# Mixture of experts behind attention: 39 blocks of 128 slots for 23 of 256, and weights converted to bf16 in DRAM ahead of the expert stage

### What does this kernel compute?

```python
xn = _layernorm(x, axis=-1)
x = x + _L0_attn_ref(xn, qkv_w, qkv_b, proj_w, proj_b) + _L0_ffn_ref(xn, gate_w, gate_b, w1, b1, w2, b2)
...
qkv = jnp.einsum('bsd,ed->bse', x, qkv_w) + qkv_b
scores = jnp.einsum('bhqe,bhke->bhqk', q, k) * scale
attn = jax.nn.softmax(scores, axis=-1)
out = jnp.einsum('bhqk,bhke->bhqe', attn, v)
out = jnp.einsum('bsd,ed->bse', out, proj_w) + proj_b
...
gate_logits = x @ gate_w + gate_b
topk_vals, topk_idx = jax.lax.top_k(gate_logits, K)
topk_w = jax.nn.softmax(topk_vals, axis=-1)
comb = jnp.sum(onehot * topk_w[..., None], axis=2)
h = jax.nn.gelu(jnp.einsum('btd,edf->ebtf', x, w1) + b1[:, None, None, :], approximate=False)
y = jnp.einsum('ebtf,efd->ebtd', h, w2) + b2[:, None, None, :]
output = jnp.einsum('ebtd,bte->btd', y, comb)
```

### What was edited?

Blocks have 128 slots, and there are 39 of them. Sixteen chunks per block stay; a chunk's f1 is now 16 matmuls of 128 columns into two halves of one accumulator, and its two Gelus cover 128 columns each. Two chunks keep even and odd buffers and the f32 fetch; the other fourteen are read from new bf16 tensors in DRAM, two chunks by one DMA. Fourteen DMAs from DRAM to DRAM fill those tensors: four issued before the dispatch of the tokens, ten after it. The block's output has two accumulators that take turns, and VectorE evicts both. The negated maxima are transposed into partitions 64 and 0 of PSUM and copied from there by ScalarE and VectorE into q's extra row; 256 small DMAs are gone.

```diff
-BT = 256
+BT = 128
 NB = 2 * S // BT + E - 1
-NALT = 4
-LAG = 4
...
+NALT = 2
+NPAIR = (NCK - NALT) // 2
+LAG = 3
...
+    d_wp = [nc.dram_tensor(f"wp_{i}", [E * 128, 8192], F32, kind="ExternalInput").ap() for i in range(NPAIR)]
...
+    d_ws = [nc.dram_tensor(f"ws{i}", [E * 128, 8192], BF16).ap() for i in range(NPAIR)]
...
+    mqbf = [sb(f"mqbf{i}", [128, 4 * 65], BF16) for i in range(2)]
...
+    wpair = [at(f"wpair{i}", [128, 8192], BF16, (16, 113, 81, 32, 48, 65, 97)[i] * K) for i in range(NPAIR)]
...
-        for k in range(32):
-            q, c = divmod(k, 4)
-            if k in (0, 4, 8):
-                e.wait_ge(sm["memset"], 8 + k)
-            e.wait_ge(sm["mq_ev"], k + 1)
-            for row, h in ((q0[q % 3][64:65, :], 0), (q1[q % 3][0:1, :], 1)):
-                for t in range(4):
-                    e.dma_start(row[:, c * QC + t * 128:c * QC + (t + 1) * 128],
-                                mqT[k % 2][4 * h + t:4 * h + t + 1, :]).then_inc(s_mq[c], 16)
-            if k == 0:
-                load_wqk(4)
-            if k in (3, 7, 11):
-                load_wqk(5 + (k - 3) // 4)
-            if k == 24:
-                for i in range(4):
-                    load_proj(i)
-        for i in range(4, 8):
+        for q in range(4, 8):
...
-            e.transpose(Mb[0:8, 0:128], mqbf[k % 2][:, :], ident).then_inc(sm["mq_tr"])
+            for t in range(4):
+                ins = e.transpose(Mb[0:65, t * 128:(t + 1) * 128], mqbf[k % 2][:, t * 65:(t + 1) * 65], ident)
+            ins.then_inc(sm["mq_tr"])
...
-                e.wait_ge(s_mq[qc], 128 * (q + 1))
+                e.wait_ge(sm["mq_ev0"], 4 * q + qc + 1)
+                e.wait_ge(sm["mq_ev1"], 4 * q + qc + 1)
...
+        transpose_block(0)
+        for s in range(NB * NCK + LAG):
+            if s < NB * NCK:
+                b, c = divmod(s, NCK)
+                if c == 0:
+                    e.wait_ge(sm["xt_ev"], b + 1)
+                if c < NALT and b % 2 == 1:
+                    e.wait_ge(s_wodd[c], 32 * (b // 2 + 1))
+                elif c < NALT:
+                    e.wait_ge(s_w[c], 32 * (b // 2 + 1))
+                elif (c - NALT) % 2 == 0:
+                    e.wait_ge(s_wp[(c - NALT) // 2], 16 * (b + 1))
                 if s >= NF1:
-                    e.wait_ge(sm["gelu"], s - NF1 + 1)
-                for dt in range(ND):
-                    ins = e.matmul(f1[s % NF1],
-                                   chunk(b, ft // 2)[:, (ft % 2) * 1024 + dt * 128:(ft % 2) * 1024 + (dt + 1) * 128],
-                                   xT_r[b % 2][:, dt, :], start=(dt == 0), stop=(dt == ND - 1))
+                    e.wait_ge(sm["gelu"], 2 * (s - NF1) + 2)
+                for f in range(2):
+                    for dt in range(ND):
+                        ins = e.matmul(f1[s % NF1][:, f * BT:(f + 1) * BT],
+                                       chunk(b, c)[:, f * 1024 + dt * 128:f * 1024 + (dt + 1) * 128],
+                                       xT[b % 2][:, dt * 128:(dt + 1) * 128], start=(dt == 0), stop=(dt == ND - 1))
                 ins.then_inc(sm["f1_mm"])
-                if ft in (16, 20) and b + 1 < NB:
-                    transpose_tile(2 * (b + 1) + (ft - 16) // 4)
+                if c == 8 and b + 1 < NB:
+                    transpose_block(b + 1)
             if s >= LAG:
-                b, ft = divmod(s - LAG, NFT)
-                e.wait_ge(sm["gelu"], s - LAG + 1)
-                if ft == 0 and b >= 1:
-                    e.wait_ge(sm["ev_dve"], b)
-                    e.wait_ge(sm["ev_act"], b)
-                w2 = 2048 + (ft % 2) * 1024
-                for tk in range(2):
+                b, c = divmod(s - LAG, NCK)
+                e.wait_ge(sm["gelu"], 2 * (s - LAG) + 2)
+                if c == 0 and b >= 2:
+                    e.wait_ge(sm["y_ev"], b - 1)
+                for f in range(2):
+                    w2 = 2048 + f * 1024
                     for hh in range(2):
-                        ins = e.matmul(half(2 + tk, hh), hb[(s - LAG) % NHB][:, tk * 128:(tk + 1) * 128],
-                                       chunk(b, ft // 2)[:, w2 + hh * 512:w2 + hh * 512 + 512],
-                                       start=(ft == 0), stop=(ft == NFT - 1))
-                if ft % 2 == 1:
-                    ins.then_inc(sm["f2_mm"])
+                        ins = e.matmul(half(2 + b % 2, hh), hb[(s - LAG) % NHB][:, f * BT:(f + 1) * BT],
+                                       chunk(b, c)[:, w2 + hh * 512:w2 + hh * 512 + 512],
+                                       start=(c == 0 and f == 0), stop=(c == NCK - 1 and f == 1))
+                ins.then_inc(sm["f2_mm"])
 
...
+            e.activation(q0[k // 4 % 3][64:65, k % 4 * QC:(k % 4 + 1) * QC], Mb[64:65, 0:QC],
+                         AF.Identity, bias=0.0, scale=1.0).then_inc(sm["mq_ev0"])
...
+        e.wait_ge(sm["b1"], 16 * NB)
+        for s in range(NB * NCK):
+            e.wait_ge(sm["f1_mm"], s + 1)
+            for f in range(2):
+                e.activation(hb[s % NHB][:, f * BT:(f + 1) * BT], f1[s % NF1][:, f * BT:(f + 1) * BT], AF.Gelu,
+                             bias=b1k[:, 2 * s + f:2 * s + f + 1], scale=1.0).then_inc(sm["gelu"])
...
+        def mq_row(k):
+
+            if k in (0, 4, 8):
+                e.wait_ge(sm["memset"], 10 + k)
+            e.wait_ge(sm["mq_tr"], k + 1)
+            e.tensor_copy(q1[k // 4 % 3][0:1, k % 4 * QC:(k % 4 + 1) * QC], Mb[0:1, 0:QC]).then_inc(sm["mq_ev1"])
...
+        def convert(i):
+
+            p, k = divmod(i, 2)
+            e.dma_start(d_ws[p][:, k * 4096:(k + 1) * 4096].rearrange("r (k n) -> r k n", k=2),
+                        d_wp[p][:, k * 4096:(k + 1) * 4096].rearrange("r (k n) -> r k n", k=2)
+                        ).then_inc(s_cv[p], 16)
+
+        for i in range(4):
+            convert(i)
...
+        for i in range(4, 2 * NPAIR):
+            convert(i)
         for b in range(NB):
-            e.wait_ge(sm["exp"], 144 + 3 * b)
...
+        def fetch_cast(b, c):
+            sem = s_wodd[c] if b % 2 == 1 else s_w[c]
+            for k in range(2):
+                e.indirect_dma_start(chunk(b, c)[:, k * 2048:(k + 1) * 2048], None, d_we[c][k],
+                                     bass.IndirectOffsetOnAxis(ap=nidx2[:, b:b + 1], axis=0),
+                                     bounds_check=last, oob_is_err=False).then_inc(sem, 16)
+
+        def fetch_pair(b, p):
+            e.indirect_dma_start(wpair[p][:, :], None, d_ws[p],
+                                 bass.IndirectOffsetOnAxis(ap=nidx[:, b:b + 1], axis=0),
+                                 bounds_check=last, oob_is_err=False).then_inc(s_wp[p], 16)
+
+
+        e.wait_ge(sm["qk_mm"], 64)
+        for c in range(NALT):
+            e.wait_ge(sm["exp"], 800 + 16 * c)
+            fetch_cast(0, c)
+        e.wait_ge(sm["s2_mm"], NU)
+        e.wait_ge(sm["av_mm"], NU)
+        for p in range(NPAIR - 2):
+            e.wait_ge(s_cv[p], 32)
+            fetch_pair(0, p)
+        e.wait_ge(sm["pj_mm"], NT)
+        for c in range(NALT // 2):
+            fetch_cast(1, c)
+        e.wait_ge(s_cv[NPAIR - 2], 32)
+        fetch_pair(0, NPAIR - 2)
+        for i in range(2):
+            e.wait_ge(s_x1[i], 16 * (NT // 2))
+        for c in range(NALT // 2, NALT):
+            fetch_cast(1, c)
+        e.wait_ge(s_cv[NPAIR - 1], 32)
+        fetch_pair(0, NPAIR - 1)
+
+        for b in range(1, NB):
+            for c in range(NALT):
+                if b + 1 < NB:
+                    e.wait_ge(sm["f2_mm"], NCK * (b - 1) + c + 1)
+                    fetch_cast(b + 1, c)
+            for p in range(NPAIR):
+                e.wait_ge(sm["f2_mm"], NCK * (b - 1) + NALT + 2 * p + 2)
+                fetch_pair(b, p)
```

More of the change, by code:

```diff
@@ L53, in build_program @@
     d_we = [[nc.dram_tensor(f"w{k + 1}_{c}", [E * 128, 2048], F32, kind="ExternalInput").ap()
-             for k in range(2)] for c in range(NCK)]
+             for k in range(2)] for c in range(NALT)]
+    d_wp = [nc.dram_tensor(f"wp_{i}", [E * 128, 8192], F32, kind="ExternalInput").ap() for i in range(NPAIR)]
     d_b2 = nc.dram_tensor("b2", [8, 1024], F32, kind="ExternalInput").ap()
@@ L71, in build_program @@
     ident, upper, ones128 = cbf[:, 0:128], cbf[:, 128:256], cbf[:, 256:384]
-    cf = sb("cf_sb", [128, 112], F32)
-    c_prio, c_low, c_step = cf[:, 0:8], cf[:, 8:72], cf[:, 72:80]
-    c_blk, c_row = cf[:, 80:80 + NB], cf[:, 104:105]
+    cf = sb("cf_sb", [128, 128], F32)
+    c_prio, c_low, c_step = cf[:, 0:8], cf[:, 8:72], cf[:, 72:88]
+    c_blk, c_row = cf[:, 88:88 + NB], cf[:, 127:128]
     qkvb = sb("qkvb_sb", [128, 16], F32)
@@ L98, in build_program @@
     K = 1024
-    arena = nc.alloc_sbuf_tensor("arena", [128, 198 * K], U8)
+    arena = nc.alloc_sbuf_tensor("arena", [128, 198 * K - 128], U8)
     abase = nc.lookup_mloc(arena).addr
@@ L135, in build_program @@
     fwidx = rsm[:, 80:80 + NB]
-    r64 = at("r64", [128, 64], F32, RT + 4736)
```

(162 more changed lines are left out.)

38 lines of the change are left out of this document (8 added, 30 removed).

### What does the profiler show before the change?

One profiled execution on the slowest core, in us unless ns is written; L12 is line 12 of the kernel. 1 busy time (PEld: TensorE's weight loads), 2 busy tenths in 40 slices (PEclk: granted clock), 3 DMA queues, 4 the chain that ended last, 5 costly groups with the idle time before them and its releaser, 6 DMA issues.

```text
span 2695.2 us, 47784 instructions; the slowest of 8 cores (2620.7 to 2695.2 us)
## 1 busy us (share of the span) xinstructions
PE 2256.3 (84%) x16576; PEld 1355.6 (50%) x16850; DVE 836.9 (31%) x944; ACT 1125.0 (42%) x2093; POOL 843.3 (31%) x843
## 2 busy tenths in 40 slices
PE   3788888888888986789898997997997979899960
PEld 2324444444444553256565664665665646566640
DVE  4278777777768961200000000000000000000014
ACT  4557777777778882022222222222222212222210
POOL 1102310000000102045454554554553535455413
PEclk9999999998889998989999999999999989999985
DMA  6342100000001517868999299298499999500128
GB/s 197 117 135 88 59 20 2 17 2 1 2 2 38 74 33 150 235 116 148 176 173 178 46 174 170 47 177 138 77 176 175 178 170 178 98 17 17 25 87 295
DMA packets 156482, 283.50 MB, mean 105 GB/s; under 512 B 78697, under 2 KB 79193, under 8 KB 156258
## 3 DMA queue, kind: packets, MB, share of 16 engines
q0 software_dynamic: 111840, 185.19, 41.9%
q1 hardware_dynamic: 38514, 83.18, 9.8%
q10 hardware_dynamic: 5904, 12.06, 1.4%
HBM read 834.76 MB, written 49.28 MB: 328 GB/s over the span
## 4 chain that ended last, share of the span: by engine, by line
PE 65%; DMA 18%; issue 5%; ACT 4%; DVE 3%; another core or an unknown queue 2%; POOL 1%; SPq 1%; ACTq 0%; DVEq 0%; POOLq 0%
PE pg L565 18%; PE pg L580 17%; DMA wck<-w,nidx 13%; PE pg L418 11%; PE pg L399 6%; PE pg L429 5%; PE pg L388 4%; PE pg L353 2%; ACT prob L661 2%; DMA xin<-x 2%; DMA xf<-x 2%; PE pg L526 1%; POOL wck L1041 1%; ACT k L628 1%
## 5 line engine op out<-in xcount | busy, mean ns | idle before, releaser
L1041 POOL DMA_INDIRECT wck<-w,nidx x648 | 641.8, 990 | 1389.5 <-ACT prob L661 534.6
L687 ACT ACTIVATE hb<-pg,b1k 128x256 bf16<-128x256 f32 x736 | 347.4, 474 | 1060.9 <-PE pg L565 979.4
L565 PE MATMUL pg<-xT,wck 128*128 128x256 bf16 x5184 | 684.2, 276 | 74.8 <-DMA wck<-w,nidx 69.2
L908 DVE TENSOR_REDUCE mqparts<-pg 128x2 f32<-128x1024 f32 x512 | 613.5, 1223 | 170.4 <-PE pg L401 160.9
L580 PE MATMUL pg<-wck,hb 128*128 128x512 bf16 x2446 | 651.7, 383 | 14.1 <-DVE yo L987 5.5
L661 ACT ACTIVATE prob<-pg 128x512 bf16<-128x512 f32 x1024 | 582.6, 597 | 175.0 <-PE pg L429 91.2
L565 PEld LDWEIGHTS pg<-xT,wck 128*128 128x128 bf16 x5184 | 510.6, 99 | 287.4 <-issue 96.9
L418 PE MATMUL pg<-q,k 65*128 65x512 bf16 (+1 forms) x950 | 384.8, 405 | 100.0 <-ACT prob L661 89.1
L580 PEld LDWEIGHTS pg<-wck,hb 128*128 128x128 bf16 x2592 | 253.9, 99 | 180.0 <-issue 14.4
L429 PEld LDWEIGHTS pg<-v_sb,prob 128*128 128x128 bf16 x4096 | 245.0, 102 | 101.8 <-issue 36.0
L429 PE MATMUL pg<-v_sb,prob 128*128 128x65 bf16 x4096 | 278.6, 201 | 12.3 <-ACT prob L661 6.4
(11 more groups left out here) (120 smaller groups left out, 955.0 us busy)
## 6 DMA issues: line engine op xcount, KB each, us to landing
xd<-zero ACTq DMA_DIRECT2D x1, 11776.0 KB, 38.2
xl<-xd SPq DMA_DIRECT2D x46, 256.0 KB
ys<-yo SPq DMA_DIRECT2D x46, 256.0 KB
wck<-w,nidx POOLq DMA_INDIRECT x648
xring<-x SPq DMA_DIRECT2D x16, 512.0 KB, 5.7
stg<-wqk SPq DMA_DIRECT2D x16, 512.0 KB, 6.4
xin<-x SPq DMA_DIRECT2D x16, 512.0 KB, 7.6
x<-x1o SPq DMA_DIRECT2D x16, 512.0 KB, 4.5
```

What stands on the lines that cost most here:

```text
L565: ins = e.matmul(f1[s % NF1], chunk(b, ft // 2)[:, (ft % 2) * 1024 + dt * 128:(ft % 2) * 1024 + (dt + 1) * 128], xT_r[b % 2][:, dt, :], st ...
L687: e.activation(hb[s % NHB][:, :], f1[s % NF1], AF.Gelu, bias=b1k[:, s:s + 1], scale=1.0).then_inc(sm["gelu"])
L908: e.reduce_max(parts[:, :, qt, kn], pg[n % 2][:, :].rearrange("p (h c) -> p h c", h=2), AX.X).then_inc(sm["red"])
L1041: e.indirect_dma_start(chunk(b, c)[:, k * 2048:(k + 1) * 2048], None, d_we[c][k], bass.IndirectOffsetOnAxis(ap=idx[:, b:b + 1], axis=0), b ...
```

### How long did it take before?

| | us |
|---|---|
| time before, median of 3 (2696.39 to 2701.69) | 2699.76 |
| the profiled execution's own time | 2696.72 |
| its span, slowest core | 2695.2 |
| spans of the eight cores | 2620.7 to 2695.2 |
| PE (matmul) busy | 2256.3 (84%) |
| ACT busy | 1125.0 (42%) |
| POOL busy | 843.3 (31%) |
| DVE busy | 836.9 (31%) |

### What was predicted before the run?

The prediction took the kernel to be bound by TensorE in the expert stage, where the change acts most. Its terms summed as 2700 - 335 + 90 - 5 = 2450 us, 8 in 10 between 2380 and 2590 us.

### What happened to the run time?

Slower: a run takes 1.8% more time than it did.

The kernel became 1.8% slower: 2747.75 us (median of 4) against 2700.73 us for the kernel before on the same chip, a ratio of 1.0176 with a 95% interval of 1.0129 to 1.0224. Each median has one execution in it that fell in a slower state of the chip (2855.04 and 2873.08 us); the ratio and its interval leave those out. The profiled execution took 2754.18 us, its span is 2752.6 us on core 0, and the eight spans run from 2659.6 to 2752.6 us.

A forecast was written before the change was run, and what follows sets the result against it.

The forecast's parts named there:

- The price of a narrow chunk: Expert stage: 16 narrow matmuls at 0.88 us and four wide ones at 0.87 us make 1.75 us per chunk.
- The expert stage: About 1445 us long before the change; 335 us removed by cheaper chunks, 90 us added by waits, mostly at expert changes.
- The price of a conversion: Weight conversions from DRAM to DRAM: 117 MB written, 720 us of DMA time at the cast rate, ending before 1000 us.
- An attention stage with idle queues: Attention stage: its queues are idle, so 720 us of conversions fit under it and should end before 1000 us.
- The projection stage loses DMA contention (15 us): Projection stage: less DMA contention, counted as 15 us saved.
- The copies of the maxima (10 us on ScalarE): ScalarE: the rows of maxima cost a little more, 10 us added.
- The rival: DRAM to DRAM copies at half the cast rate; first block waits until near 1600 us, kernel about 2890 us; slower 8%.

### Why was the prediction wrong?

The prediction was 2450 us, from 2380 to 2590; measured were 2747.75 us against 2700.73. The main cause is the price of the fourteen DMAs that convert the weights from f32 to bf16, DRAM to DRAM: 79 us each, and some 1110 us together, where 720 were forecast. With only four of them left, and those issued after the tokens' dispatch, the kernel took 2479.5 us. The 268 us between that and the changed kernel come in two parts. Putting the four ahead of the dispatch costs 170 us (2649.77 us): the scatter of the tokens stands behind them in GpSimd's one queue, ScalarE must not overwrite the buffer that the scatter reads until the scatter has landed, and attention stands still until about 498 us. The other ten cost 98 us more (2747.75 us): they run until 1289 us, and beside them the projection began 22 to 39 us later on the eight cores, in part for its weights, and took 48 to 57 us longer, on core 0 150 us against 96 without them (a load of x took 18.2 us in the median, against 7.6 before).

- **The price of a narrow chunk: right.** Forecast were 1.75 us for 16 matmuls of 128 columns and four of 512; the trace has 1.76. The 16 narrow matmuls, each with a weight load of its own, took 0.90 us, where eight of 256 columns had taken 0.88.
- **The expert stage: right in its length, less so in what it gave back.** Forecast were 1445 us before and about 1200 after, with 90 us of waits; on the core that the forecast was read from it took 1446 us before and 1227 after, a gain of 220 us where 245 were forecast. On core 0, now the slowest, it had taken only 1386 us and took 1251 after, a gain of 135; with four conversions it took 1214. A pair of 2.1 MB arrived every 5.8 to 6.7 us at a change of expert (forecast 6.6), and TensorE waited 65.6 us for pairs on core 0 of the changed kernel and 42 to 79 us on the eight cores (forecast 70).
- **The price of a conversion: this step failed.** I took 117 MB at the rate of the fetches that cast, 164 GB/s written: 720 us, done before 1000 us. But those fetches read DRAM and write on-chip memory, while a conversion writes DRAM too. Measured were 79 us for one where the forecast had 51, so some 1110 us for fourteen, with the end at 1289 us. Halving the bytes read, with the bytes written kept and no cast, cut one transfer to 52 us; reads and writes of DRAM together make 319 to 323 GB/s in both. The plain transfers before made 315, and the casting fetches, at 164 to 175 GB/s written, read twice that, 328 to 350.
- **"An attention stage with idle queues": this failed too.** The DMA engines were idle, but GpSimd's queue was not: the dispatch is issued into it behind the conversions, and ScalarE waits for the dispatch before its first write of attention's output. That wait was in the kernel before too, where ScalarE passed it at 322 us; now it passed at 498. The prediction has no term for what stands behind the conversions in the queue, nor for who waits for it.
- **"The projection stage loses DMA contention (15 us)": wrong in sign.** The projection would have been that much shorter with the conversions done: it took 89 to 96 us on the eight cores with four, against 98 to 105 before. Beside ten more it took 140 to 150 us.
- **The copies of the maxima (10 us on ScalarE): not seen.** With four conversions behind the dispatch attention ended 2 us later in the mean of the eight cores, between 12 us earlier and 24 us later.
- **The rival** that was named, conversions at half the rate of the casting fetches, which would hold the first block until near 1600 us, was the right one with the wrong size and way: 79 us each and not 102. The first block did not wait for them; the scatter and the projection's loads did.

The Trainium skill, HBM Reference, Specifications (TRN2), gives about 358 GB/s to each core where two share a memory stack. The 319 to 323 GB/s of read and written bytes here lie a tenth under that figure, so the trace agrees with it if both directions are counted, which is this text's reading. By that figure alone a conversion of 25.2 MB would take 70 us, an estimate from that page.

What stays open: whether the limit on the sum lies in the memory or in the DMA engines, since all eight cores ran the same transfers in every run; what part the cast has in it; and why the expert stage took 38 us longer on core 0 with all fourteen conversions than with four ahead of the dispatch.

### What carries over to other kernels?

Price a DRAM to DRAM transfer by the bytes that it reads plus those that it writes, and ask whether the idle stretch is long enough for that; here 352 MB, 1110 us at the rate measured, were put under a stretch of about 900 us. Before bulk work goes into an ordered queue, list what is issued after it on that queue, and for each item who waits for it, waits for a reused buffer included: here the engine that wanted to write it had to wait until the scatter had read it. When a forecast is read from the slowest core, look at the others too: a gain of 220 us on that core was one of 135 us on the core that was slowest afterwards. Order alone does not help when the bulk is too long: with all conversions behind the dispatch, the kernel took 2830.11 us.

### What did the runs show of the hardware?

Small loads on another queue pass beside a saturated one, but slowly. With conversions filling the DMA engines through the whole projection, the median load of 512 KB of x took 46.4 us, in place of 7.6 in the kernel before. By the queues' view of 1100 to 1300 us in the kernel with all conversions behind the dispatch, the loads' queue (q1) moved 8.61 MB at 16.2% of the engines, and GpSimd's (q0) 19.19 MB at 84.7%:

```profile
q0 software_dynamic: 2375, 19.19, 84.7%
q1 hardware_dynamic: 2373, 8.61, 16.2%
```

The packets of the first are about 8 KB and of the second about 3.6 KB, and as many of each went through, 2375 and 2373. So the engines seem to take turns by packet, whatever its length. The Trainium skill, DMA: Bandwidth & Descriptors, Queues, rings and completion order, says that an engine goes round its queues and changes only at the end of a packet; the equal counts agree, if a packet of the profile is one of the page's.
